# The first tile's normalisation and the last tile's stores, each moved across a stage border

### What is the reference?

```python
x = L0_attn_x                                   # (4, 512, 512) float32: 2048 rows of 512
x = x + 0.5 * ffn(layernorm(x), gate_cp, up_cp, down_cp)
x = x + attn(layernorm(x), W_qkvz, W_ba, conv_w, dt_bias, A_log, norm_w, W_out)
x = x + 0.5 * ffn(layernorm(x), gate_cp, up_cp, down_cp)
...
def ffn(h, gate_cp, up_cp, down_cp):            # weights interpolated from control points
    gate_w, up_w = spline(gate_cp, 2048, 512), spline(up_cp, 2048, 512)
    down_w = spline(down_cp, 512, 2048)
    return (silu(h @ gate_w.T) * (h @ up_w.T)) @ down_w.T
```

### What was edited?

Tile 0 is loaded by SyncE in the weight stage. VectorE takes the statistics of 128 rows after each of the units 1 to 4 and scales 128 rows after each of the units 7 to 10; GpSimd takes one power of four columns after unit 5. The identity, the constants and `xnext` live on into the feed-forward stage, which starts with a tile that is normalised. The stores of tile 3 are no longer issued in the feed-forward stage: the norm stage's SyncE issues all 16 after its own loads, ahead of its wait for all stores and of the load of the fourth tile. `E` is 1 in the first feed-forward block and 0 in the second, which is as it was.

```diff
+                sp.dma_start(xnext[:], x_dram.rearrange("(t s p) h -> t p s h", s=4, p=P)[0]).then_inc(x_in, 16)
+                sp.dma_start(keep[:], turn_in).then_inc(keep_in, 16)
+                sp.wait_ge(keep_in, 16)
...
             @block.gpsimd
             def _(pool):
+                nc.gpsimd.memset(half[:], -0.5).then_inc(half_set, 1)
                 nc.gpsimd.memset(f32(st_g[:]), 0.0).then_inc(zeroed, 1)
                 nc.gpsimd.memset(f32(st_b[:]), 0.0).then_inc(zeroed, 1)
                 pool.dma_start(wts[:, 0:2 * GSUM], gsum_in).then_inc(sums_in, 16)
@@ -384,6 +389,10 @@
                 for u in range(UNITS + 4):
                     pool.wait_ge(hi_done, u + 1)
                     nc.gpsimd.tensor_tensor(weights(u, False), quarters(merged[:, u % 2, :]), f32(weights(u, True)), ALU.subtract).then_inc(lo_done, 1)
+                    if u == 5:
+                        pool.wait_ge(half_set, 1)
+                        pool.wait_ge(stats_done, 4)
+                        nc.gpsimd.tensor_tensor(rstd[:], mv[:, :, 1], half[:], ALU.pow).then_inc(rstd_done, 1)
...
                     V.copy_predicated(merged[:, u % 2, :], mask, ps_right[u % 2][:]).then_inc(merge_done, 1)
+                    if 1 <= u <= 4:
+                        dve.wait_ge(x_in, 16)
+                        chain(V.bn_stats(stats[:, u - 1, :], xnext[:, u - 1, :]))
+                        chain(V.bn_aggr(mv[:, u - 1, :], stats[:, u - 1, :]))
+                        V.tensor_scalar(mv[:, u - 1, 1:2], mv[:, u - 1, 1:2], EPS_LN, None, ALU.add).then_inc(stats_done, 1)
+                    if 7 <= u <= 10:
+                        dve.wait_ge(rstd_done, 1)
+                        chain(V.tensor_scalar(xnext[:, u - 7, :], xnext[:, u - 7, :], mv[:, u - 7, 0:1], rstd[:, u - 7:u - 6],
+                                              ALU.subtract, ALU.mult))
...
+        E = 0 if ready is None else 1
+        ident, keep, xnext = ready or (sb("ident", [P, P]), sb("keep", [P, 3]), sb("xnext", [P, 4, H]))
         half = sb("half", [P, 4])
-        xnext = sb("xnext", [P, 4, H])
...
                 def store(t):
                     sp.wait_ge(y_done, 4 * (t + 1))
                     if w_known:
-                        for a, b, n in runs[0::2] if t == NT - 1 else runs:
+                        for a, b, n in runs:
                             sp.dma_start(yv[t][:, :, a:a + n], xres[:, :, b:b + n]).then_inc(y_out, 16)
                     else:
                         for s in range(4):
                             sp.dma_start(yv[t][:, s, :], xres[:, s, :]).then_inc(y_out, 16)
 
-                sp.dma_start(xnext[:], xv[0]).then_inc(xnext_in, 16)
-                sp.dma_start(ident[:], cst_in[:, C_ID:C_ID + P]).then_inc(consts_in, 16)
-                sp.dma_start(keep[:], turn_in).then_inc(consts_in, 16)
+                if not E:
+                    sp.dma_start(xnext[:], xv[0]).then_inc(xnext_in, 16)
+                    sp.dma_start(ident[:], cst_in[:, C_ID:C_ID + P]).then_inc(consts_in, 16)
+                    sp.dma_start(keep[:], turn_in).then_inc(consts_in, 16)
                 for t in range(NT):
                     if t + 1 < NT:
                         sp.wait_ge(turned, 4 * (t + 1))
@@ -709,10 +727,10 @@
                         sp.dma_start(rows[t - 1][:], yv[t - 1]).then_inc(rows_in[t - 1], 16)
                     if t == 0 and w_known:
                         sp.dma_start(w_dram, wts[:].bitcast(F32)).then_inc(w_stored, 16)
-                store(NT - 1)
                 if w_known:
                     sp.wait_ge(w_stored, 16)
                 else:
+                    store(NT - 1)
...
-                if w_known:
-                    last = y_dram.rearrange("(t s p) h -> t p s h", s=4, p=P)[NT - 1]
-                    act.wait_ge(y_done, 4 * NT)
-                    for a, b, n in runs[1::2]:
-                        act.dma_start(last[:, :, a:a + n], xres[:, :, b:b + n]).then_inc(y_out, 16)
...
                     V.scalar_tensor_tensor(xres[:, s, :], acc[s][:], 0.5, xres[:, s, :], ALU.mult, ALU.add).then_inc(y_done, 1)
 
-                for s in range(4):
-                    norm_stats(0, s)
-                for s in range(4):
-                    norm_scale(0, s)
+                if not E:
+                    for s in range(4):
+                        norm_stats(0, s)
+                    for s in range(4):
+                        norm_scale(0, s)
                 for j in range(HB):
                     low_x(0, j)
-                dve.wait_ge(consts_in, 32)
+                if not E:
+                    dve.wait_ge(consts_in, 32)
...
                 def turn_x(t, j):
-                    pe.wait_ge(normed_done, 4 * (t + 1))
+                    if t + 1 - E:
+                        pe.wait_ge(normed_done, 4 * (t + 1 - E))
...
                 sp.dma_start(nw[:], norm_w.rearrange("(p a) -> p a", a=1)).then_inc(more_in, 16)
+                for a, b, n in runs:
+                    sp.dma_start(x_dram.rearrange("(t s p) h -> t p s h", s=4, p=P)[3][:, :, a:a + n], xres[:, :, b:b + n]).then_inc(stored, 16)
                 sp.wait_ge(stored, all_stored)
                 sp.dma_start(resid[:, CH:2 * CH, :], xv[3]).then_inc(x_in[3], 16)
...
-        spline_phase(nc, geo, wts, sums_in, *spline_in, cst_in)
-        ffn_phase(nc, "f1_", geo, x_in, x_res, x1, cst_in, turn_in, wts, w_dram, True, w_in, extra_in[0], rows, rows_in, stored)
+        ready = tuple(ctx.enter_context(nc.sbuf_tensor("f1_" + n, shape, F32))
+                      for n, shape in (("ident", [P, P]), ("keep", [P, 3]), ("xnext", [P, 4, H])))
+        spline_phase(nc, geo, wts, sums_in, *spline_in, cst_in, x_in, turn_in, *ready)
+        xres = ffn_phase(nc, "f1_", geo, x_in, x_res, x1, cst_in, turn_in, wts, w_dram, True, w_in, extra_in[0], rows, rows_in, stored, ready)
```

More of the change, by code:

```diff
@@ L312, in groups, with spline_phase @@
     return wts[:, 2 * GSUM:WTS].rearrange("p (g n) -> p g n", g=4)[:, :, at:at + n]
-def spline_phase(nc, geo, wts, sums_in, taps_in, phase_in, gpow_in, dpow_in, gmask_in, dmask_in, gsum_in, dsum_in, cst_in):
+def spline_phase(nc, geo, wts, sums_in, taps_in, phase_in, gpow_in, dpow_in, gmask_in, dmask_in, gsum_in, dsum_in, cst_in, x_dram, turn_in, ident, keep, xnext):
     X, L, step, part = geo["X"], len(geo["extra"]), geo["step"], geo["part"]
@@ L333, in sem @@
             return sems[-1]
-        ident = sb("ident", [P, P])
         tap_g, phi_g, d_g = sb("tap_g", [P, 4, NG]), sb("phi_g", [P, NG]), sb("d_g", [P, NG, 4])
@@ L342, in spline_phase @@
         st_a, st_b = sb("st_a", [P, 4, 3, P], F32R), sb("st_b", [P, 4, 3, P], F32R)
+        half, stats, mv, rstd = sb("half", [P, 4]), sb("stats", [P, 4, 6]), sb("mv", [P, 4, 2]), sb("rstd", [P, 4])
         own = sb("own", [P, 4 * P])
@@ L349, in spline_phase @@
             sem("tap_g_in"), sem("tap_d_in"), sem("eval_in"), sem("deval_in"), sem("ident_in"))
+        x_in, keep_in, half_set, stats_done, rstd_done = sem("x_in"), sem("keep_in"), sem("half_set"), sem("stats_done"), sem("rstd_done")
         zeroed, link, stacked_g, stacked_d = sem("zeroed"), sem("link"), sem("stacked_g"), sem("stacked_d")
@@ L598, in _, with ffn_phase @@
                     pool.sem_clear(s)
-def ffn_phase(nc, tag, geo, x_dram, res_dram, y_dram, cst_in, turn_in, wts, w_dram, w_known, w_in, extra_in, rows=(), rows_in=(), stored=None):
+def ffn_phase(nc, tag, geo, x_dram, res_dram, y_dram, cst_in, turn_in, wts, w_dram, w_known, w_in, extra_in, rows=(), rows_in=(), stored=None, ready=None):
     NT = TOK // 512
@@ L622, in sem @@
             return sems[-1]
-        ident = sb("ident", [P, P])
-        keep = sb("keep", [P, 3])
+        E = 0 if ready is None else 1
+        ident, keep, xnext = ready or (sb("ident", [P, P]), sb("keep", [P, 3]), sb("xnext", [P, 4, H]))
         half = sb("half", [P, 4])
-        xnext = sb("xnext", [P, 4, H])
         stats = sb("stats", [P, 4, 6])
@@ L738, in move_extra @@
                             pool.dma_start(iextra[at:at + 1, :], src[p:p + 1, k, :].bitcast(F32)).then_inc(extra_in[c], 16)
-                for t in range(NT + 1):
+                for t in range(E, NT + 1):
                     for s in range(4 if t < NT else 0):
-                        pool.wait_ge(stats_done, 4 * t + s + 1)
-                        if t >= 1:
-                            pool.wait_ge(normed_done, 4 * (t - 1) + s + 1)
+                        pool.wait_ge(stats_done, 4 * (t - E) + s + 1)
+                        if t - E >= 1:
+                            pool.wait_ge(normed_done, 4 * (t - E - 1) + s + 1)
                         nc.gpsimd.tensor_tensor(rstd[:, s:s + 1], mv[:, s, 1:2], half[:, s:s + 1], ALU.pow).then_inc(rstd_done, 1)
@@ L749, in _ @@
                                 move_extra(t - 1, c)
-                pool.wait_ge(rstd_done, 4 * NT)
+                pool.wait_ge(rstd_done, 4 * (NT - E))
             @block.scalar
@@ L828, in norm_stats @@
```

(12 more changed lines are left out.)

### What does the profiler show before the change?

One profiled execution on the slowest core, in us unless ns is written; L12 is line 12 of the kernel. 1 busy time (PEld: TensorE's weight loads), 2 busy tenths in 40 slices (PEclk: granted clock), 3 DMA queues, 4 the chain that ended last, 5 costly groups with the idle time before them and its releaser, 6 DMA issues. The chain is left out here.

```text
span 3707.2 us, 76976 instructions
## 1 busy us (share of the span) xinstructions
PE 3519.3 (95%) x29092; PEld 2939.4 (79%) x29092; DVE 2105.9 (57%) x4063; ACT 2091.0 (56%) x5635; POOL 2235.9 (60%) x2675
## 2 busy tenths in 40 slices
PE   5997799999999999999999999999999999996898
PEld 3885588888888888888888888888888888884787
DVE  4655455555555555555555555555555555552564
ACT  3444566666666666666666666666666666662343
POOL 2112677777777777777777777777777777762110
PEclk8998899999999999999999999999999999997999
DMA  3415122222212121212122212221212121111421
GB/s 149 133 46 81 36 69 70 69 70 69 70 69 70 70 70 69 70 69 71 69 70 69 70 69 70 69 70 69 70 69 70 69 71 69 69 58 43 158 58 35
DMA packets 206382, 268.04 MB, mean 72 GB/s; under 512 B 86080, under 2 KB 116800, under 8 KB 204864
## 3 DMA queue, kind: packets, MB, share of 16 engines
q1 hardware_dynamic: 196752, 247.21, 20.3%
q0 software_dynamic: 4464, 14.36, 1.0%
q10 hardware_dynamic: 4800, 1.56, 0.3%
HBM read 173.76 MB, written 89.13 MB: 71 GB/s over the span
## 5 line engine op out<-in xcount | busy, mean ns | idle before, releaser
L1969 ACT ACTIVATE at_t<-at_inv 128x512 f16<-128x512 f32 x768 | 460.0, 599 | 511.8 <-PE at_inv L1780 511.8
L1559 PE MATMUL at_proj<-x_hi,at_w_hi 128*128 128x512 f32 x1024 | 437.1, 427 | 3.1 <-PEq L1148 3.1
L1559 PE MATMUL at_proj<-x_hi,at_w_lo 128*128 128x512 f32 x1024 | 421.3, 411 | 0.0
L1559 PE MATMUL at_proj<-x_lo,at_w_hi 128*128 128x512 f32 x1024 | 415.3, 406 | 0.0
L2304 POOL TENSOR_TENSOR at_gt_lo<-at_cst,at_gates 128x512 fp32r<-128x512 f32 x256 | 261.8, 1043 | 251.6 <-PE at_misc L1559 251.6
L2156 DVE TENSOR_TENSOR at_pml<-at_prod,at_cst 128x256 f16<-128x256 f32 x768 | 323.0, 421 | 147.5 <-PE at_prod L1559 136.3
L2124 DVE TENSOR_TENSOR rows<-at_misc,rows 128x512 f32<-128x512 f32 x256 | 177.1, 692 | 283.8 <-PE at_misc L1559 283.0
L1559 PE MATMUL at_prod<-at_t,at_nlhi 128*128 128x64 f16 (+1 forms) x3584 | 287.2, 197 | 24.8 <-ACT at_t L1967 13.4
L1559 PE MATMUL at_proj<-at_w_hi,x_hi 128*128 128x256 f32 x1024 | 309.5, 302 | 0.8 <-DVE at_cv_q L2079 0.8
L1559 PE MATMUL at_proj<-at_w_hi,x_lo 128*128 128x256 f32 x1024 | 309.7, 302 | 0.0
L1559 PE MATMUL at_proj<-at_w_lo,x_hi 128*128 128x256 f32 x1024 | 304.3, 297 | 0.0
(11 more groups left out here) (291 smaller groups left out, 10633.3 us busy)
## 6 DMA issues: line engine op xcount, KB each, us to landing
rows<-x SPq DMA_DIRECT2D x64, 1024.0 KB, 5.6
x<-rows SPq DMA_DIRECT2D x64, 1024.0 KB, 4.2
at_gb<-decays SPq DMA_DIRECT2D x64, 512.0 KB, 3.6
at_raw<-w_qkvz SPq DMA_DIRECT2D x45, 512.0 KB, 3.6
ffn_weights<-ffn_w SPq DMA_DIRECT2D x1, 11776.0 KB, 36.6
ffn_w<-ffn_weights POOLq DMA_DIRECT2D x4, 2688.0 KB, 23.0
at_raw<-w_out SPq DMA_DIRECT2D x16, 512.0 KB, 3.5
f_xnext<-x_in SPq DMA_DIRECT2D x4, 1024.0 KB, 5.3
```

The costliest lines, as they stand in the source:

```text
L1559: return nc.tensor.matmul(out, lhsT, rhs, start=start, stop=stop)
L1969: own["a_t"].up(A(grown(t16[:, s % R].rearrange("p a t -> p (a t)"), s // R), grown(psT[s % R], s // R), ACT.Copy))
```

### What were the times without the change?

| what | value |
|---|---|
| median of 3 runs | 3702.89 us (3702.61 to 3704.11) |
| the profiled execution: its time, its span | 3708.96 us, 3707.2 us |
| mean granted clock of TensorE | 0.981 |
| busy share PE, DVE, ACT, POOL | 95%, 57%, 56%, 60% |
| weight stage, first feed-forward, norm stage, attention begin at | 0, 61.08, 344.93, 401.75 us |
| weight loop: time of a unit, idle of GpSimd in it | 2.56 us, 1.28 us |
| statistics of 128 rows on VectorE (three instructions) | 0.69 + 0.18 + 0.15 us |
| scaling of four times 128 rows, VectorE | 1.91 us |
| power on GpSimd, 128x1, 128x4 | 0.57 us, 1.05 us |
| landing of a 1 MB load, tile 0; third and fourth tile | 5.3 us, 7.6 us |

### What was expected?

The prediction took both places to be gaps at stage borders where TensorE idles behind a serial chain, not bound by arithmetic. It summed 3702.9 - 11.2 - 5.5 = 3686.2 us and forecast 3686 us, range 3681 to 3692.

### Did it help?

The edit hardly moved the run time (-0.45%).

The changed kernel takes 3688.07 us (median of 7 runs, 3684.80 to 3692.02) against 3703.05 us (7 runs, 3701.76 to 3708.49) for the kernel before beside it: 15.0 us by the medians, a ratio of 0.9955 with a 95% interval of 0.9946 to 0.9965. Timed anew later it was 3687.50 us (5 runs) against 3705.55 us (15 runs), ratio 0.9952 (0.9938 to 0.9965). The profiled execution took 3688.07 us, its span is 3686.1 us and TensorE's mean granted clock 0.985. That of before was one of the longer ones, so its span, 21 us longer, is not the gain; the stages are read one by one.

What follows compares the result with a forecast made beforehand.

Steps and rivals of the forecast that it cites:

- The first border: Start of the first feed-forward stage: TensorE no longer waits for tile 0's load, statistics and scalings; gain 11.2 us.
- The work moved into the weight loop is free: Weight loop: about 1 us of statistics, later 0.5 us of scaling, fits VectorE's 1.82 us idle; the power fits GpSimd's 1.28.
- The barrier without stores: End of the feed-forward stage: without the last 16 stores ahead of the barrier, the norm stage begins 6.4 us earlier.
- The stores behind SyncE's loads: Norm stage: the fourth tile's load waits for 16 stores issued behind the loads; 0 to 2 us of 6.4 come back.
- a faster load of the constants: Norm stage: any gain from the constants landing sooner would be eaten by the wait for the fourth tile.
- The second border's net: Last feed-forward adds to attention: 6.4 us from the barrier, less 0 to 2 us of wait; gain 5.5 us.
- The way to the other side: Attention and second feed-forward, 3,300 us: a TensorE clock grant of 0.975 would cost 20 us, ending at 3706 us.

Runs made afterwards that it cites:

- second pair of profiles: Kernel before and whole change, each timed and profiled again with no edit: ratio to the kernel before 0.9998 and 0.9952 (3705.29 and 3687.50 us).

### Why was the prediction right?

The forecast was 3686 us in 3681 to 3692; measured were 3688 us, and 15.0 us gained by the medians against 16.7 forecast. The main cause of the outcome is that TensorE no longer waits, at the start of the first feed-forward stage, for the load and the normalisation of tile 0: it turns (transposes) its first block at 61.49 us in place of 72.38, 10.9 us earlier. With this part alone the ratio to the kernel before was 0.9962 and attention began 11.1 us earlier; on that kernel's own chip the last adds of the stage began 11.1 us earlier than in a kernel without the early tile (322.82 against 333.90). The second cause is the last tile's stores, which no longer stand ahead of the norm stage: moved alone they gave 4.2 us until attention. That kernel's ratio was 0.9976, 8.7 us by the medians; the 4.5 us beyond the border are not explained. The whole change brought attention forward by 15.8 us against one profile of the kernel before and by 14.5 against another. Attention itself is unchanged within the scatter: 3017.9 and 3024.1 us in the two profiles of the kernel before, 3019.4 to 3021.7 in the changed kernels.

**The first border, forecast as 11.2 us.** Right in mechanism and nearly in size. The prediction took it that TensorE can begin with the stage once tile and identity are ready. TensorE's start came 10.9 us earlier and the last adds of the stage 10.4 (334.31 to 323.94). The half microsecond between them lies right after the start: in the first 12 us from TensorE's first turn its granted clock was 0.66 before and 0.62 after, that is a longer stretch at the lower of its two levels, 1.2 GHz, although the engine had been idle for 5.4 us only, where it had been 16.6. The row of busy time by stretch of the kernel before (length, busy PE, PEld, DVE, ACT and POOL, granted clock, DMA share, GB/s):

```profile
72.38:84.38 12.00, 10.59 (x40) 8.68 (x41) 3.52 (x5) 2.99 (x5) 0.00 (x0) 0.66 0.66 238
```

The same row of after:

```profile
61.49:73.49 12.00, 10.59 (x38) 8.71 (x39) 3.52 (x5) 2.99 (x5) 0.52 (x2) 0.62 0.68 238
```

TensorE's and VectorE's busy times agree to a few hundredths of a microsecond; the clock differs. Most of that half microsecond is one execution's: in a second pair of profiles the start came 11.1 us earlier and the last adds 10.9, with a granted clock of 0.63 before and 0.61 after.

**The work moved into the weight loop is free.** Right: the loop makes a unit of the weights every 2.56 us as before. The power took 1.05 us and left 0.28 of GpSimd's 1.28 us of idle time. But one size in this step was wrong: a scaling of 128 rows was put at 0.5 us, and took 1.39 to 1.48 us, as the last section tells. VectorE's idle time ahead of a merge shrank from 1.82 us to 0.51 to 0.54, and the loop had that much to give; that the wrong size cost nothing was luck.

**The barrier without stores, forecast as 6.4 us.** Right: last adds to the norm stage's begin took 4.16 us in place of 10.62, 6.5 us less; in the second pair of profiles it was 6.0 less.

**The stores behind SyncE's loads, forecast to give back 0 to 2 us of these 6.4.** The fourth tile is read back from DRAM once every store has landed, and now all 16 are issued behind the norm stage's own loads. The norm stage grew from 56.82 to 57.84 us, 1.0 us; in the second pair of profiles by 2.3 (55.55 to 57.88). The mechanism was right, and so was the remark that a faster load of the constants would be eaten by the same wait: TensorE's first turn came 3.4 us after the load's issue in place of 7.3, and the lead of 20.4 us that the norm stage had on the kernel before just ahead of the fourth tile shrank to 14.7 at that tile's first statistics. Two terms were mis-sized and cancel in part, which is luck. The loads ahead of the stores were put at 5.8 us and took 3.9. The stores with their landing were put at 13.0 us, as for a tile stored in the middle of the feed-forward stage, and took 16.6 us, while the norm stage's loads were still moving; they took 18.3 us in the kernel with the stores moved alone. So the fourth tile's load was issued 20.5 us after the stage's begin and not 18.8. With that load put ahead of the stores, and taken from another tile's rows that were already stored, the wait of 5.55 us was gone, the norm stage lasted 51.6 us in place of 57.8, and the kernel took 3682.65 us.

**The second border's net, forecast as 5.5 us.** The stretch from the last adds to attention was 67.44 us before and 62.00 after in the first pair of profiles, 5.4 us less; 65.68 and 62.03 in the second pair, 3.7 less; and on one chip it was 67.87 in the kernel with the early tile alone and 63.68 in the one with the moved stores alone, 4.2 less. The forecast is at the upper end. The sum of the gains was 1.7 us too high by the medians, and most of that may lie here; the scatter is as large.

**The way to the other side** was a mean granted clock of TensorE of 0.975 in place of 0.981. It was 0.983 to 0.987 in the runs of the changed kernel, and 0.981 to 0.984 in those of the kernel before whose clocks are on record.

### What carries over to other kernels?

At a barrier between stages, look for what the next stage does before its main engine starts, and whether the stage before has idle slots in a loop that is bound by another chain: the load and 6 us of normalisation cost nothing there. Stores moved behind a barrier don't vanish: what reads them back waits for the same bytes later, so place that load's need beside the sum of issue and landing, and size the stores by what else moves at that time, not by a quiet stretch. Between two profiles compare stage by stage, and profile the unchanged kernel twice before a difference of some microseconds in an untouched stage is believed.

### What did the runs show of the hardware that was not expected?

**A scaling of VectorE took three times as long beside GpSimd's subtraction.** Four scalings of 128x512 took 1.91 us together in the kernel before, with GpSimd at work in less than half of that time. In the weight loop one took 1.39 to 1.48 us, each time beside a subtraction of GpSimd that reads and writes SBUF: that of 47.16 ended at 48.43 and the scaling at 48.71; that of 49.72 ended at 50.99 and the scaling at 51.27. Not every instruction of VectorE was longer there. The statistics, beside the same subtraction, took as long as alone, 0.68 us:

```profile
39.51 1.27 POOL L391 TENSOR_TENSOR ffn_w<-sp_merged,ffn_w 128x512 fp32r<-128x512 f32 x1 [1.29 <-ACT ffn_w L571]
39.57 0.68 DVE L480 BATCH_NORM_STATS2 sp_stats<-f_xnext 128x6 f32<-128x512 f32 x1
```

The rows show the coincidence and no run took GpSimd's work away, so that the scaling waits for GpSimd is argued, not shown. It agrees with the Trainium skill, SBUF — State Buffer, section "Who interferes with whom": a `tensor_scalar` of VectorE in a mode with two ports and an instruction of GpSimd exclude each other for the whole of an instruction, and the one that comes second is blocked.

**Many small stores hold up what is behind them, and take longer behind large loads.** 16 stores of 58 to 70 KB took 8.8 to 9.6 us to issue in the third tile and 9.8 to 11.2 us in the second, over all profiles, but 12.7, 13.4, 14.1 and 15.3 us in the norm stage, the longest where two tile loads stood ahead of them in place of one. The constants (130 KB) landed in 2.1 us with no store in flight and in 7.3 us behind the last tile's stores. The row of DMA issues of the kernel before (KB each, us to landing):

```profile
at_cst<-cst SPq DMA_DIRECT2D x1, 130.0 KB, 7.3
```

That of after:

```profile
at_cst<-cst SPq DMA_DIRECT2D x1, 130.0 KB, 2.1
```

The Trainium skill, DMA: Bandwidth & Descriptors, section "Bandwidth", advises transfers of 1 MiB and more; here the tile's 1 MB in 16 stores took 16.6 us until all had landed, and the same megabyte read back in one load 6.0 us. The two differ in direction and in what else was moving, so the size of the transfers is not shown to be the only reason.

**The feed-forward stage's length follows the granted clock of its first 12 us.** With the whole change the stage took 262.49 and 262.55 us in two profiles. On chip 15, where the kernel before was timed slowest of all at 3708.23 us, it took 260.62 us in the kernel that has only the early tile 0 and 260.61 us in the one whose fourth tile is loaded ahead of the stores. The row by stretch for the kernel with the early tile alone, to set beside those of 72.38 and 61.49 above:

```profile
62.24:74.24 12.00, 10.21 (x43) 8.13 (x43) 3.92 (x6) 4.01 (x7) 0.52 (x2) 0.84 0.71 238
```

There the granted clock of the first 12 us was 0.84, 0.85 with the fourth tile's load ahead of the stores and 0.88 with the stores moved alone, all on chip 15, against 0.61 to 0.66 in the four profiles of the whole change and of the kernel before; in the rest of the stage it was 1.00 in all seven. TensorE had been idle for 5.4 us before the start both at 0.84 and at 0.62, so the idle time isn't what differs. Why the clock rose sooner on that chip, and why the kernel before took longer there all the same, stays open.
